# First batch group of a recommendation tower: layer 0 unsplit, a tile's sum divided between two engines, gathers spread anew

## The diff under test

Quads 1 to 4, whose products are made during group 0, are multiplied with unsplit fp32 operands, as quad 0 is; VectorE's product goes to SBUF in place of `x_rot`. For the tiles of group 0, GpSimd makes the first two adds of each sum, and VectorE the last three, at the end of the following tile. In group 0 the gathers of group 1 are taken off tile 0 and put on tiles 1 to 6 (3.5 each), those of group 2 are two per tile in tiles 10 to 15, and the other 27 of group 2 go to the first eight tiles of group 1. The second part of the layer 1 weights is loaded after the gathers of group 0 have landed, the layer 2 weights at the start of group 1, and the MLP weights are waited for at group 1.

```diff
+POOL_STEPS, FINISH_U = 2, BANKS - 1
+THIRD_LAST, THIRD_PER_TILE = 8, 2
+def is_whole(n):
+    return n <= QUADS
+def splits_before(n, c):
+    return 0 if is_whole(n) else CHUNKS * (n - QUADS - 1) + c
...
-        va, vb, vs = x2[0:RPC * F, 0:CHUNKS, :], x2[0:RPC * F, CHUNKS:2 * CHUNKS, :], x2r[0:RPC * F, 0:CHUNKS, :]
+        va, vb = x2[0:RPC * F, 0:CHUNKS, :], x2[0:RPC * F, CHUNKS:2 * CHUNKS, :]
+        vs = w2_sb[0:RPC * F, F - CHUNKS:F, :]
...
+        def shared(j):
+            return POOL_STEPS if j == 0 else None
         def add_up(eng, j, i):
...
-            for n, (to, of, count) in enumerate(steps):
+            for n, (to, of, count) in enumerate(steps[:shared(j)]):
...
+            if j == 0:
+                return
             eng.wait_ge(add_step, done + len(steps))
+            if j == 1 and i == 0:
+                eng.wait_ge(x2_ready, TILES)
+            last_add(eng, j, i, left)
+        def finish_sum(eng, i):
+            s = parts[:, i % 2]
+            steps, left = halvings(features_of(True, i) + 2)
+            rest = steps[POOL_STEPS:]
+            eng.wait_ge(add_step, POOL_STEPS * (i + 1))
+            for n, (to, of, count) in enumerate(rest):
+                if n:
+                    eng.wait_ge(finish_step, len(rest) * i + n)
+                eng.tensor_tensor(s[:, to:to + count], s[:, to:to + count], s[:, of:of + count],
+                                  ALU.add).then_inc(finish_step, 1)
+            eng.wait_ge(finish_step, len(rest) * (i + 1))
+            last_add(eng, 0, i, left)
...
             for k, banks in enumerate(W1_PARTS):
+                if k:
+                    x0_is_gathered(sp, 0)
...
-            sp.wait_ge(block_ready, PICKS)
-            sp.dma_start(w2_sb[:], w2.rearrange("(f g) m -> g f m", g=M)).then_inc(w2_in, 16)
             for j in range(GROUPS):
                 for s in range(SLOTS):
+                    if j == 1 and s == 0:
+                        sp.wait_ge(block_ready, PICKS)
+                        sp.wait_ge(l0_done, CHUNKS * (QUADS + 1))
+                        sp.dma_start(w2_sb[:], w2.rearrange("(f g) m -> g f m", g=M)).then_inc(w2_in, 16)
...
-            def spread(n):
+            def spread(g, n):
+                early = TILES - GATHER_FROM
+                if g == 1 and n > early:
+                    first = spread(1, early)
+                    return first - (first - F) * (n - early - 1) // (GATHER_LAST - 1)
+                if g == 2:
+                    first = THIRD_PER_TILE * early
+                    return THIRD_PER_TILE * n if n <= early else first - (first - F) * (n - early) // THIRD_LAST
                 return min(F, -(-F * n // GATHER_TILES))
...
-                    if i < GATHER_LAST and j + 1 < GROUPS:
+                    if i < (THIRD_LAST if j == 1 else GATHER_LAST) and j + 1 < GROUPS:
...
-                if n == 0:
-                    pe.wait_ge(z_ready, c + 1)
-                    pe.matmul(x1_ps[:], vs[0:rows, c, :], z0[0:rows, c, :],
+                if is_whole(n):
+                    pe.wait_ge(z_ready, CHUNKS * n + c + 1)
+                    pe.matmul(x1_ps[:], vs[0:rows, c, :], (x_rot if n else z0)[0:rows, c, :],
                               start=(c == 0), stop=(c == CHUNKS - 1)).then_inc(l0_done, 1)
...
-            pe.wait_ge(mlp_in, 16 * 6)
             for j in range(GROUPS):
+                if j == 1:
+                    pe.wait_ge(mlp_in, 16 * 6)
...
-                if chunk_due(j, s, HI):
+                if chunk_due(j, s, HI) and not is_whole(chunk_due(j, s, HI)[1]):
...
-                if chunk_due(j, s, LO):
+                if chunk_due(j, s, LO) and not is_whole(chunk_due(j, s, LO)[1]):
...
-                    dve.tensor_tensor(z_ps[0:rows, :], a_ps[0:rows, :], x_rot[0:rows, c, :], ALU.mult).then_inc(z_ready, 1)
+                    dve.tensor_tensor(x_rot[0:rows, c, :] if is_whole(n) else z_ps[0:rows, :],
+                                      a_ps[0:rows, :], x_rot[0:rows, c, :], ALU.mult).then_inc(z_ready, 1)
...
                     ahead(j, s)
+                    if u == FINISH_U and j * TILES + i > 0 and j * TILES + i <= TILES:
+                        finish_sum(dve, j * TILES + i - 1)
```

## The program it belongs to

```python
e = stack([tbl_f[ids[:, f]] for f in range(39)], axis=1)     # 1024 x 39 x 16
x0 = xk = e
for W in (f0, f1, f2):                                       # 39*39, 128*39, 128*39 rows; 128 columns
    z = einsum('bfd,bgd->bfgd', x0, xk).reshape(b, f * g, d)
    xk = einsum('bpd,pm->bmd', z, W)
    outs.append(xk)
z = sum(concatenate(outs, axis=1), axis=-1)                  # 1024 x 384
h = maximum(concatenate([z, dense_ctx], 1) @ W_top1 + b_top1, 0)
h = maximum(h @ W_top2 + b_top2, 0)
y = h @ W_top3
```

## The kernel as it stood

| what | value |
|---|---|
| median of 3 runs | 1313.21 us (1312.55 to 1313.78) |
| time of the profiled execution | 1313.74 us |
| span of its profile | 1311.7 us |
| busy: PE, DVE, ACT, POOL | 96%, 88%, 62%, 74% of the span |
| chain that ended last, by engine | PE 84%, POOL 7%, DVE 4%, issue 3% |
| first layer 1 product of group 0 (L632) | starts at 52.44 us |
| three products of a split layer 0 chunk (L607), in the chain | 0.70 us |
| VectorE accumulation of one feature (L1007), mean | 342 ns |

### Profiler output for the unedited kernel

The page is one execution under the profiler, slowest core; times in us unless marked ns, Lnnn a source line. Parts: engine busy times, 40 slices in busy tenths (PEclk is TensorE's granted clock), DMA queues, the critical chain, the costliest instruction groups (busy, mean ns, idle before and its releaser), DMA issues.

```text
span 1311.7 us, 22863 instructions
## 1 busy us (share of the span) xinstructions
PE 1262.8 (96%) x6027; PEld 1028.7 (78%) x6027; DVE 1159.3 (88%) x3661; ACT 810.9 (62%) x2491; POOL 977.0 (74%) x965
## 2 busy tenths in 40 slices
PE   3799999999999999999999999999999999999998
PEld 3566777788878888788887888878887888878886
DVE  6899999999899988999889998899989998899970
ACT  1556865675566756667556765667556675566543
POOL 6688788878788687877888788886878865565640
PEclk7899999999999999999999999999999999999999
DMA  7451232113221231213222132211312123120201
GB/s 206 128 134 36 63 76 66 51 28 87 55 61 38 50 85 41 57 30 80 60 52 56 25 84 61 59 47 33 89 43 61 37 59 78 39 56 22 36 0 17
DMA packets 105218, 78.28 MB, mean 60 GB/s; under 512 B 52358, under 2 KB 77904, under 8 KB 104980
## 3 DMA queue, kind: packets, MB, share of 16 engines
q1 hardware_dynamic: 94122, 73.52, 22.2%
q0 software_dynamic: 9408, 2.43, 2.0%
q10 hardware_dynamic: 1560, 0.90, 0.2%
HBM read 16.24 MB, written 4.94 MB: 16 GB/s over the span
## 4 chain that ended last, share of the span: by engine, by line
PE 84%; POOL 7%; DVE 4%; issue 3%; ACT 1%; DMA 1%; POOLq 0%; DVEq 0%; ACTq 0%
PE u_ps L632 58%; PE x_ps L607 10%; PE post_ps L661 5%; PE post_ps L652 5%; POOL xg L491 4%; POOL parts L374 3%; DVE parts L1007 2%; PE post_ps L671 2%; PE post_ps L679 1%; PE post_ps L549 1%; DVE z_lo L873 1%; DVE z_ps L882 1%; ACT parts L844 1%; DMA xg<-tbl,ids_all 1%; PE u_ps L652 1%
## 5 line engine op out<-in xcount | busy, mean ns | idle before, releaser
L1007 DVE SCALAR_TENSOR_TENSOR parts<-u_ps,xp,parts 128x128 f32<-128x128 f32 x2816 | 780.6, 342 | 75.4 <-PE u_ps L632 68.5
L844 ACT ACTIVATE parts<-u_ps,xp 128x128 f32<-128x128 f32 x1920 | 551.9, 372 | 368.7 <-PE u_ps L632 363.8
L374 POOL TENSOR_TENSOR parts<-parts 128x1024 f32<-128x1024 f32 x508 | 621.1, 1223 | 195.6 <-ACT parts L844 107.4
L632 PE MATMUL u_ps<-w_hi,x_hi 128*128 128x512 f32 (+1 forms) x1280 | 556.9, 435 | 7.3 <-DVE parts L1007 5.4
L632 PE MATMUL u_ps<-w_hi,x_lo 128*128 128x512 f32 (+1 forms) x1280 | 496.5, 388 | 0.0
L632 PE MATMUL u_ps<-w_lo,x_hi 128*128 128x512 f32 (+1 forms) x1280 | 495.3, 387 | 0.0
L491 POOL DMA_INDIRECT xg<-tbl,ids_all x294 | 283.5, 964 | 83.8 <-issue 61.8
L632 PEld LDWEIGHTS u_ps<-w_hi,x_hi 128*128 128x128 f32 x1280 | 241.5, 189 | 69.7 <-DVE parts L1007 26.0
L632 PEld LDWEIGHTS u_ps<-w_hi,x_lo 128*128 128x128 f32 x1280 | 240.2, 188 | 49.6
L632 PEld LDWEIGHTS u_ps<-w_lo,x_hi 128*128 128x128 f32 x1280 | 242.1, 189 | 39.1
L770 ACT ACTIVATE z_hi<-z_ps 117x512 fp32r<-117x512 f32 (+1 forms) x217 | 130.9, 603 | 63.8 <-DVE z_ps L882 59.5
(11 more groups left out here) (105 smaller groups left out, 624.9 us busy)
## 6 DMA issues: line engine op xcount, KB each, us to landing
x_rot<-xt SPq DMA_DIRECT2D x620, 78.0 KB
x2r<-x SPq DMA_DIRECT2D x256, 32.0 KB
xg<-tbl,ids_all POOLq DMA_INDIRECT x294
x_rows<-xp SPq DMA_DIRECT2D x8, 320.0 KB, 4.8
blk<-x_rows SPq DMA_DIRECT2D x128, 20.0 KB
wt_sb<-W_top SPq DMA_DIRECT2D x1, 768.0 KB, 10.1
w_cols<-L_rec_f SPq DMA_DIRECT2D x1, 760.5 KB
w_rows<-L_rec_f SPq DMA_DIRECT2D x1, 760.5 KB
```

The costliest lines, as they stand in the source:

```text
L374: eng.tensor_tensor(s[:, to:to + count], s[:, to:to + count], s[:, of:of + count], ALU.add).then_inc(add_step, 1)
L632: last = pe.matmul(out, x1[:, q % 2, r * P:(r + 1) * P], w[:, cols], start=(k == 0), stop=(k == 2))
L844: act.activation(parts[:, i % 2, features_of(True, i, u) + k, :], u_ps[s % RING][:, k * M:(k + 1) * M], ACT.Copy, scale=xp[:, j % 2, i, f: ...
L1007: dve.scalar_tensor_tensor(acc, prod, x0, acc, ALU.mult, ALU.add).then_inc(dve_part, 1)
```

## Measured

The kernel now needs 4.4% more time.

The changed kernel took 1371.72 us, the median of 6 runs, against 1313.2 us before on the same chip: a ratio of 1.0442, with a 95% interval of 1.0428 to 1.0456. The profiled span is 1372.7 us, 61.0 us longer than before; the profiled run, 1374.48 us, was the slowest of the six.

A forecast was written before the change was run, and what follows sets the result against it. In group 0 GpSimd sets the pace first, then VectorE and TensorE bind in turn; from group 1 on, matrix products fill the chain. Sum: 1313.2 - 8 - 2 + 2.5 = about 1305.5 us, range 1300 to 1311.

The forecast's parts named there:

- the price of VectorE's three adds: Group 0: VectorE's adds of 256, 128 and 128 columns cost an estimated 1.1 us per tile, from 0.34 us for 128 columns.
- VectorE at 8.7 us per tile, group 0 8 us shorter: Group 0: VectorE stays at about 8.7 us per tile; with all 16 tiles at 8.7 to 8.8, 148 us shrink by about 8.
- The rival that was named: Group 0: VectorE, waiting in order for GpSimd's two adds, takes 9.4 us per tile; group 1 returns 4; 1317 us; slower 0.06.
- The unsplit layer 0: Group 0: TensorE pays 0.86 us per unsplit chunk instead of 0.70 us, about 4 us in all, partly hidden.
- 28 subtractions: Group 0: VectorE loses 28 subtractions of 0.68 us, 19 us, or 1.2 us per tile.
- The start: 2 us of gain expected: Start: the wait for the last gathers shortens, but the second part of the weights lands late; 2 us gained.
- the 3 to 4 us that were forecast: Start: the 6.8 us wait for the last gathers shortens by 3 to 4 us.
- Group 1: 2 to 3 us of loss expected for the six more gathers: Group 1, eight tiles: 27 instead of 21 gathers of group 2, GpSimd still making all five adds; 2 to 3 us lost.

## Review

### Why the prediction was wrong

**Main cause.** The change lets VectorE make the last three adds of each tile's sum, both operands in SBUF, at the end of the following tile. That is the moment when GpSimd begins its own two adds (2.40 and 1.29 us), and VectorE's adds stand still while those run: 3.97 us per tile in place of 1.0 us. Moved to mid-tile, with all else unchanged, the three adds took 16.0 us instead of 63.6 us over group 0 and the kernel 1309.4 us instead of 1371.7 us. With the adds left at the end of the tile and GpSimd made to wait for them, it took 1316.4 us. With the division of the adds alone put into the kernel before, it took 1375.9 us in its one run. The slow part is the meeting of the two engines, not the adds, their place or the hand-over.

**What holds VectorE.** In the changed kernel a held add of VectorE lasted until GpSimd's add of 2.40 or 1.29 us had ended, and one of 128 columns beside a gather alone took 0.29 us. VectorE's accumulations, which scale a product from PSUM and add it to a partial sum in SBUF, weren't held: ten took 2.67 us beside gathers alone (in the changed kernel), and 2.67 us under GpSimd's adds (in the run where GpSimd waits):

```profile
101.53 3.78 POOL L403 TENSOR_TENSOR parts<-parts 128x1024 f32<-128x1024 f32 x2 [1.12 <-DVE x L434]
...
101.92 2.67 DVE L1075 SCALAR_TENSOR_TENSOR parts<-u_ps,xp,parts 128x128 f32<-128x128 f32 x10
```

The common buffer of partial sums isn't what holds them: at the start of the changed kernel, VectorE's subtractions and GpSimd's copies, which share no buffer, met in the same way (below). The Trainium skill, in its page "SBUF — State Buffer", "Who interferes with whom", states that a VectorE instruction with two SBUF inputs contends with a GpSimd instruction that reads SBUF. By that rule the adds are held and the accumulations are not; the traces agree with both.

**The step that failed: the price of VectorE's three adds.** The prediction put them at 1.1 us per tile, from the 0.34 us of VectorE's accumulation of 128 columns; in the changed kernel they took 3.97 us. As a price of the work 1.1 us was right: apart from GpSimd they took 1.0 us. But that row is of an instruction with one operand in PSUM, run at any moment. The adds have both in SBUF, and the change itself fixes the moment: the last features of tile i, after which VectorE turns to the adds of tile i - 1, are what GpSimd's adds of tile i wait for. That could be read from the diff. The prediction left out that the two would meet, and put its cost at nothing; it took 3.0 us more per tile in the adds alone.

**VectorE at 8.7 us per tile, group 0 8 us shorter.** This is what the prediction made of that price. Without the meeting it was nearly right: with the adds in mid-tile a tile took 8.90 us, and group 0 was 5.2 us shorter than before (142.3 against 147.5 us). With the meeting a tile took 12.65 us, and group 0 was 54.9 us longer.

**The rival that was named.** The prediction's way to a slower kernel was that VectorE, in order, waits for GpSimd's adds, at 9.4 us per tile and 1317 us in all. The direction was that of the result, the mechanism wasn't. The three adds had 1.1 us of idle time before them in all of group 0, and none before the first of the three, which is the one that waits for GpSimd's sum; they themselves were long.

**From 47.6 us of held adds to 60 us.** The adds take 63.6 - 16.0 = 47.6 us longer than in the kernel with the adds in mid-tile, and group 0 202.4 - 142.3 = 60.1 us. The other 12.5 us are put down to the restart: the four banks of `u_ps`, the PSUM ring for TensorE's products, fill, TensorE stops, and its clock falls. Two stretches of the changed kernel, one such stop and what followed it (busy us of PE, PEld, DVE, ACT and POOL, then the granted clock, the DMA share and GB/s):

```profile
112.50:115.20 2.70, 0.00 (x0) 0.00 (x0) 2.60 (x7) 1.04 (x5) 2.24 (x3) 1.00 0.28 83
115.30:120.00 4.70, 4.66 (x13) 3.69 (x14) 3.68 (x14) 3.28 (x9) 2.60 (x3) 0.64 0.08 7
```

No product ran in the first stretch; in the second, of the two levels 2.4 and 1.2 GHz, the clock stood mostly at the lower (mean 0.64), and products began 0.42 us apart in place of 0.23 us. Over 100 to 150 us the granted clock was 0.90, in the kernel with the adds in mid-tile 1.00. How much of the 12.5 us the lower clock and the refilling of the banks make up wasn't measured, so this part is argued, not shown.

**The unsplit layer 0.** The prediction priced an unsplit chunk at 0.86 us of TensorE, and that was right (two instructions, 0.86 us in the chain). That VectorE was freed of 28 subtractions did next to nothing while the adds were held: 12.65 us per tile with them gone, 12.74 us in the kernel before with the division of the adds alone, which keeps them.

**The start: 2 us of gain expected, 1.4 us lost.** The gathers did land sooner, by the 3 to 4 us that were forecast: GpSimd's copies of them began at 33.45 us, before at 37.00 us. But they then met VectorE's seven subtractions for `v_lo`, which have both operands in SBUF. The timeline of the changed kernel:

```profile
33.45 2.94 POOL L374 COPY xp<-xg 128x468 f32<-128x468 f32 x3 [2.35 <-DMA xg<-tbl,ids_all]
...
33.69 3.66 DVE L1039 TENSOR_TENSOR v_lo<-w_sb,v_hi 117x128 fp32r<-117x128 f32 x7 [1.63 <-ACT v_hi L880]
```

And before:

```profile
32.08 1.50 DVE L973 TENSOR_TENSOR v_lo<-x2r,v_hi 117x128 fp32r<-117x128 f32 x7 [1.63 <-ACT v_hi L817]
...
37.00 2.99 POOL L354 COPY xp<-xg 128x468 f32<-128x468 f32 x3 [5.94 <-DMA xg<-tbl,ids_all]
```

So VectorE was done with the seven 3.8 us later than before: 1.6 us because they began later, which wasn't looked into, and 2.2 us because they were held. The chain of waits in the changed kernel runs through them:

```profile
33.69 3.66 DVE v_lo L1039 x7
37.35 3.01 DVE w_lo L1025 x5
...
40.73 2.91 PE u_ps L651 x12
```

The second part of the weights came later too: ScalarE waited 0.90 us for it and began at 40.42 us, before at 40.24 us. That wait isn't on the chain. With the adds in mid-tile, a kernel with the same start, the copies met the next five subtractions instead (5.42 us; 3.08 us in the changed kernel), and group 0 began as late, at 54.93 us.

**Group 1: 2 to 3 us of loss expected for the six more gathers, none found.** (The prediction's terms add up to 1305.7 us; it wrote about 1305.5 us, which changes nothing.) With the adds in mid-tile, tile 1 to tile 9 of group 1 took 74.3 us, before 75.0 us. In the changed kernel, all from tile 1 of group 1 on took 1101.8 us, before 1101.9 us.

### What to carry to other kernels

Before work is moved from GpSimd to VectorE, ask which operands it has in SBUF, and what GpSimd will be doing at the moment when the program order lets it run: here two engines released by the same event met in all 16 tiles. A group whose mean doesn't follow its shape (128 columns slower than 256) and has almost no idle time before it may be held by another engine; look for the instruction that ends with it. A different place in the order, a few banks away, can be worth more than the work that was moved.

### What the runs showed of the hardware

- When VectorE's adds met GpSimd's, VectorE paid nearly all: GpSimd's adds of 1,024 and 512 columns took 2.402 and 1.293 us on average in the changed kernel, and 2.398 and 1.291 us where they met none of VectorE's. That isn't so of every meeting: with the adds in mid-tile, GpSimd's three copies at the start met VectorE's subtractions of 512 columns, and the copies too grew, to 3.76 us from the 2.94 us of the changed kernel.
- A short lead by the profile didn't always save VectorE's add. In the changed kernel one of 128 columns that began at 72.34 us, 0.60 us before GpSimd's add, took 3.15 us; another, at 136.22 us and 0.01 us ahead, took its 0.29 us, and GpSimd's add took 2.53 us. GpSimd's spans in a profile are rough, so the true order of the two isn't known.
- Two fp32 instructions of an unsplit chunk begin 0.43 us apart, so a chunk takes 0.86 us, against 0.70 us for three products of its split parts.
